# A convolution kernel on TensorE: two planes of each early group moved two slots behind the other two

### What is the reference?

```python
t1 = p1_w * x                       # one weight per channel and row
t2 = x + t1
t4 = relu(x)
t5 = unfold(x, 3, 7, pad 1, 3)      # 21 taps
t7 = einsum('oc,nchw->nohw', p7_w, t4)
t8 = unfold(t7, 1, 5, dilation 3, pad 6)
t9 = x[:, :, None] - t8             # mean over the 5 taps: t12
t10 = einsum('ngihw,goi->ngohw', t2 in 4 groups, p10_w)
t11 = einsum('nck,nmk->ncm', t1, t5) / sqrt(h * w)
t13 = einsum('ncm,nmk->nck', t11, t10) / sqrt(c * 21)
out = maximum(t13, t9.mean(2))
```

### What was edited?

In the first image planes 0 and 3 of groups 0 to 3 run two slots behind planes 1 and 2, interleaved with those of the current group, and the fourth group's planes go to a fourth buffer laid over base. The order of the singles, of the box sums, of the copies of base and of the seeds of x follows; two p7 products move behind the first y times t1. The first sum plane is loaded and computed in one piece, and the difference plane of group 1 is made by GpSimd. t1 is multiplied two parts a slot. From image 1 on the order of the slots is as before. Left out of the diff are shifts of an index that follow from the two items fewer, and declarations.

```diff
...
         ps_p7 = bank("ps_p7")
         ps_t13 = bank("ps_t13")
-        early_p7 = {1: ps_t13, 3: ps_y[0][1]}
+        early_p7 = {1: ps_t13, 3: ps_y[0][1], 4: ps_t13}
         tail_p7 = {1: ps_y[2][0], 3: ps_y[2][1], 4: ps_y[0][1], 5: ps_y[2][0], 6: ps_t13}
         tail_t13 = [ps_y[0][0], ps_y[1][1], ps_y[2][1], ps_y[0][1], ps_y[2][0], ps_y[1][0], ps_t13, ps_p7]
...
         U_STEPS = 3
         BOX_STEPS = 3
-        def inner(b, planes):
-
-            return v_planes[:, b, planes, 1:1 + BLOCKS_IN, :]
+
+        v_fourth = base[:, 3:8, :].rearrange("p h c -> p (h c)")[:, 0:4 * BLOCKS_PAD * PAIRS].rearrange(
+            "p (v j r) -> p v j r", v=4, j=BLOCKS_PAD)
+
+        def v_of(u):
+
+            if u == LATE - 1:
+                return v_fourth
+            return v_planes[:, u if u < LATE else (u + 2) % 3]
+
+        def inner(u, planes):
+
+            return v_of(u)[:, planes, 1:1 + BLOCKS_IN, :]
         def wait(eng, s, value):
             if value > 0:
...
             def load_group(u):
                 if u >= UNITS:
                     return
-                wait(sp, v_ready, 3 * (u - 3) + 3)
+                if u == 3:
+                    sp.wait_ge(early_ready, 2)
+                    sp.wait_ge(outer_ready, 2)
+                elif u == 4:
+                    sp.wait_ge(early_ready, 4)
+                    sp.wait_ge(outer_later, 1)
+                else:
+                    wait(sp, v_ready, 3 * (u - 5) + 3)
                 for order in range(2):
-                    first = 0
-                    if u == 0 and order == BACK:
-
-                        first = FIRST_BLOCKS
-                        sp.dma_start(xw[:, 0, BACK, :, 0:first], x_conv[0, 0, BACK, :, :, 0:first]).then_inc(xw_part, 16)
-                    sp.dma_start(xw[:, u % 3, order, :, first:], x_conv[u // GROUPS, u % GROUPS, order, :, :, first:]
-                                 ).then_inc(xw_loaded[u % 3][order], 16)
+                    sp.dma_start(xw[:, u % 3, order], x_conv[u // GROUPS, u % GROUPS, order]).then_inc(
+                        xw_loaded[u % 3][order], 16)
             def load_natural(n, f):
                 wait(sp, t2_ready, 8 * (n - 1) + 2 * f + 2)
...
                 nc.gpsimd.tensor_tensor(u[:, U_2], u[:, U_1], u[:, U_2], ALU.subtract).then_inc(u_later, 1)
             nc.gpsimd.memset(v_planes[:, :, :, 0:BLOCKS_PAD:BLOCKS_PAD - 1, :], 0.0).then_inc(edges_zeroed, 1)
-            pool.wait_ge(v_ready, 3)
+            nc.gpsimd.memset(v_fourth[:, :, 0:BLOCKS_PAD:BLOCKS_PAD - 1, :], 0.0).then_inc(edges_zeroed, 1)
+            pool.wait_ge(early_ready, 4)
             weights(2)
-            pool.wait_ge(v_ready, 9)
+            nc.gpsimd.tensor_tensor(inner(1, V_3), xw[:, 1, BACK, 1, :, 1:PAIRS + 1], xw[:, 1, BACK, 1, :, 0:PAIRS],
+                                    ALU.subtract).then_inc(outer_later, 1)
             weights(3)
             pool.wait_ge(small_loaded, SMALL)
             nc.gpsimd.tensor_scalar_add(p1_plus[:], p1_sb[:], 1.0).then_inc(p1_plus_ready, 1)
             for q in range(8):
-                pool.wait_ge(m_done, 2 + q // 3)
+                pool.wait_ge(m_done, 1 + q // 2)
                 t1_part(0, q)
             for n in range(1, N_IMG):
...
                 if n == 0 and h < 5:
                     if h == 3:
                         act.wait_ge(y_turned, 2 * GROUPS)
-                    else:
-                        wait(act, base_ready, h - 1)
+                    elif h > 1:
+                        act.wait_ge(base_ready, h // 2)
                 elif n < LAST or h == 0:
                     act.wait_ge(base_ready, i)
                 elif h in (1, 3):
...
                     return
                 act.wait_ge(p7_done, 8 * n + h + 1)
                 wait(act, stored[h], 16 * n)
+                if n == 0 and h == 3:
+                    act.wait_ge(m_done, LATE)
                 copy(base[:, h, :], p7_bank(n, h)[:]).then_inc(base_ready, 1)
             def t2_half(n, h):
...
             copy_two(3)
             relu(0, 1)
             t2_half(0, 1)
+
+            copy_two(4)
+            relu(0, 2)
             base_half(0, 0)
             seed_x(0, 2)
+            seed_x(0, 3)
             base_half(0, 1)
-
-            copy_two(4)
-            seed_x(0, 3)
-            relu(0, 2)
+            seed_x(0, 4)
             t2_half(0, 2)
+            relu(0, 3)
             base_half(0, 2)
-            seed_x(0, 4)
             base_half(0, 3)
-            relu(0, 3)
             t2_half(0, 3)
             scale_a(0)
             base_half(0, 4)
...
                 x1, _ = second_rows(u, FRONT)
                 if u == 0:
                     nc.vector.tensor_tensor(inner(u, V_2), x1, x2, ALU.subtract).then_inc(early_ready, 1)
-                    x1, _ = second_rows(0, BACK)
-                    _, x2 = first_rows(0, BACK)
-                    for blocks, loaded in ((slice(0, FIRST_BLOCKS), xw_part),
-                                           (slice(FIRST_BLOCKS, BLOCKS_IN), xw_loaded[0][BACK])):
-                        dve.wait_ge(loaded, 16)
-                        nc.vector.tensor_tensor(inner(0, V_1)[:, blocks], x1[:, blocks], x2[:, blocks],
-                                                ALU.add).then_inc(early_ready, 1)
                 else:
                     low(u, early_ready)
-                    dve.wait_ge(xw_loaded[u][BACK], 16)
-                    sum_plane(u, early_ready)
-
-            def early_difference(u, steps):
-                x1, x3 = second_rows(u, BACK)
-                nc.vector.tensor_tensor(inner(u, V_3), x3, x1, ALU.subtract).then_inc(v_ready, steps)
+                dve.wait_ge(xw_loaded[u][BACK], 16)
+                sum_plane(u, early_ready)
             def low(u, ready):
                 b = u % 3
                 second = first_rows(b, FRONT)[1].unsqueeze(1).broadcast_to([P, 2, BLOCKS_IN, PAIRS])
-                nc.vector.tensor_tensor(inner(b, slice(V_0, V_2 + 1)), xw[:, b, FRONT, :, :, 0:PAIRS], second,
+                nc.vector.tensor_tensor(inner(u, slice(V_0, V_2 + 1)), xw[:, b, FRONT, :, :, 0:PAIRS], second,
                                         ALU.subtract).then_inc(ready, 1)
             def sum_plane(u, ready):
                 b = u % 3
-                nc.vector.tensor_tensor(inner(b, V_1), second_rows(b, BACK)[0], first_rows(b, BACK)[1],
+                nc.vector.tensor_tensor(inner(u, V_1), second_rows(b, BACK)[0], first_rows(b, BACK)[1],
                                         ALU.add).then_inc(ready, 1)
             def planes_low(u):
                 if u >= UNITS:
                     return
                 dve.wait_ge(xw_loaded[u % 3][FRONT], 16 * (u // 3 + 1))
-                wait(dve, m_done, u - 2)
+                if u >= LATE:
+                    dve.wait_ge(m_done, u - 2 - (u < LATE + 3))
                 low(u, v_ready)
             def planes_high(u):
...
                 dve.wait_ge(xw_loaded[b][BACK], 16 * (u // 3 + 1))
                 sum_plane(u, v_ready)
                 x1, x3 = second_rows(b, BACK)
-                nc.vector.tensor_tensor(inner(b, V_3), x3, x1, ALU.subtract).then_inc(v_ready, 1)
+                nc.vector.tensor_tensor(inner(u, V_3), x3, x1, ALU.subtract).then_inc(v_ready, 1)
             def seeds(u):
...
             weights(1)
             early_planes(1)
             x0, x2 = first_rows(0, FRONT)
-            nc.vector.tensor_tensor(inner(0, V_0), x0, x2, ALU.subtract).then_inc(v_ready, 1)
-            early_difference(0, 2)
+            nc.vector.tensor_tensor(inner(0, V_0), x0, x2, ALU.subtract).then_inc(outer_ready, 1)
+            x1, x3 = second_rows(0, BACK)
+            nc.vector.tensor_tensor(inner(0, V_3), x3, x1, ALU.subtract).then_inc(outer_ready, 1)
             seeds(0)
-            early_difference(1, 3)
             planes_low(2)
             planes_high(2)
-            turn_y(0)
             seeds(1)
             planes_low(3)
             planes_high(3)
-            box_pairs(0, 0)
-
-            turn_y(1)
+            turn_y(0)
+
             seeds(2)
-            box_fours(0, 0)
             planes_low(4)
             planes_high(4)
-
-            turn_y(2)
+            turn_y(1)
+
             seeds(3)
-            box_last(0, 0)
             planes_low(5)
             planes_high(5)
-            box_pairs(0, 1)
-            box_fours(0, 1)
-
+            turn_y(2)
+
+            seeds(4)
+            box_sums(0, 0)
             turn_y(3)
-            seeds(4)
-            box_last(0, 1)
+            box_sums(0, 1)
             planes_low(6)
             planes_high(6)
             box_sums(0, 2)
...
                 return u_planes[rows, u % GROUPS, plane, at:at + width]
             def data_of(rows, u, plane, block):
-                return v_planes[rows, u % 3, plane, block:block + BLOCKS, :].rearrange("p j r -> p (j r)")
+                return v_of(u)[rows, plane, block:block + BLOCKS, :].rearrange("p j r -> p (j r)")
```

(83 more changed lines are left out.)

### What did one profiled run look like?

How to read it: one execution, slowest core, us unless ns; L and a number is a source line. 1 busy time by engine, 2 the same in 40 slices (tenths; PEclk the granted TensorE clock), 3 DMA queues, 4 the chain that set the end, 5 groups by cost and what they waited for, 6 DMA issues and landing times.

```text
span 393.4 us, 10249 instructions
## 1 busy us (share of the span) xinstructions
PE 384.3 (98%) x4034; PEld 170.1 (43%) x4034; DVE 328.0 (83%) x396; ACT 253.9 (65%) x721; POOL 88.5 (22%) x76
## 2 busy tenths in 40 slices
PE   6999999999999999999999999999999999999996
PEld 3222383433833337333563336433383333732383
DVE  6889977999898896888968889688878889688645
ACT  2263548777677682776746774667727768277790
POOL 0335303322022221222022220222202222122300
PEclk9999999999999999999999999999999999999999
DMA  8999218684776946777567846679377783453115
GB/s 296 406 406 408 68 36 353 223 287 162 267 244 247 327 138 238 275 245 249 192 222 253 291 158 210 224 258 334 114 255 246 244 317 109 148 204 107 56 56 213
DMA packets 29248, 89.37 MB, mean 227 GB/s; under 512 B 3344, under 2 KB 4368, under 8 KB 29200
## 3 DMA queue, kind: packets, MB, share of 16 engines
q1 hardware_dynamic: 29200, 88.72, 63.8%
HBM read 71.93 MB, written 16.78 MB: 225 GB/s over the span
## 4 chain that ended last, share of the span: by engine, by line
PE 92%; DVE 5%; DMA 1%; issue 1%; SPq 0%; DVEq 0%
PE ps_y L783 40%; PE ps_y L867 15%; PE ps_t L805 12%; PE ps_p L805 12%; PE ps_y L794 9%; DMA xw<-x_conv 1%; PE ps_y L1020 1%; PE ps_y L805 1%; DVE box L609 1%; DVE yT L591 1%; DVE v_planes L546 1%; DVE box L618 1%; DVE ps_y L578 0%; PE ps_p L917 0%; DVE v_planes L552 0%
## 5 line engine op out<-in xcount | busy, mean ns | idle before, releaser
L783 PE MATMUL ps_y<-v_planes,u_planes 64*64 64x512 f32 x1536 | 192.2, 595 | 3.0 <-DVE v_planes L531 1.7
L264 POOL TENSOR_TENSOR t1T<-t1T,p1T_sb 128x512 f32<-128x512 f32 x64 | 82.9, 1317 | 268.6 <-PE ps_y L794 235.3
L368 ACT ACTIVATE t<-xn,p_plus 128x64 f32<-128x64 f32 x512 | 128.0, 334 | 0.0
L805 PE MATMUL ps_t<-t,aT 64*64 64x512 f32 x440 | 113.2, 590 | 0.2
L805 PE MATMUL ps_p<-box,p_fifth 64*64 64x512 f32 x440 | 113.1, 589 | 0.3 <-DVE box L618 0.3
L783 PEld LDWEIGHTS ps_y<-v_planes,u_planes 64*64 64x64 f32 x1536 | 57.3, 132 | 119.3 <-issue 104.4
L591 DVE STREAM_TRANSPOSE yT<-ps_y 128x512 f32<-128x512 f32 x64 | 42.0, 695 | 36.5 <-PE ps_y L794 36.5
L296 ACT ACTIVATE base<-ps_p 128x512 f32<-128x512 f32 x57 | 34.0, 597 | 57.7 <-PE ps_p L805 56.9
L867 PEld LDWEIGHTS ps_y<-t1T,yT 128*128 128x128 f32 x512 | 57.8, 192 | 6.5 <-issue 6.5
L867 PE MATMUL ps_y<-t1T,yT 128*128 128x128 f32 x512 | 59.3, 277 | 0.0
L625 DVE TENSOR_TENSOR base<-ps_t,base 128x512 f32<-128x512 f32 x56 | 38.4, 686 | 11.6 <-PE ps_t L805 11.3
(11 more groups left out here) (58 smaller groups left out, 170.1 us busy)
## 6 DMA issues: line engine op xcount, KB each, us to landing
xw<-x_conv SPq DMA_DIRECT2D x63, 561.0 KB, 6.6
xn<-x_nat SPq DMA_DIRECT2D x32, 512.0 KB, 4.5
t1T<-x_pix SPq DMA_DIRECT2D x32, 512.0 KB, 5.0
out<-base SPq DMA_DIRECT2D x63, 256.0 KB, 4.8
u_planes<-w_tiles SPq DMA_DIRECT2D x4, 336.0 KB, 6.7
xw<-x_conv SPq DMA_DIRECT2D x1, 297.0 KB, 5.5
xw<-x_conv SPq DMA_DIRECT2D x1, 264.0 KB, 5.5
out<-base SPq DMA_DIRECT2D x2, 128.0 KB, 2.0
```

The costliest lines, as they stand in the source:

```text
L264: nc.gpsimd.tensor_tensor(part, part, p1T_sb[:, e, :].unsqueeze(1).broadcast_to([P, 4, C]), ALU.mult).then_inc(t1_ready, 1)
L368: last = nc.scalar.activation(t2[:, h, W * r:W * (r + 1)], xn[:, f, at:at + W], ACT.Copy, scale=p1_plus[:, 8 * h + r:8 * h + r + 1])
L783: last = nc.tensor.matmul(dst[TILE * pair:TILE * pair + TILE, :], weights_of(rows_of(half), u, weights, TILE * k, TILE), data_of(rows_of(h ...
L805: last = nc.tensor.matmul(dst[cols, 0:data.shape[-1]], weights[rows, cols], data[rows, :], start=start, stop=False, skip_group_check=True)
```

### How fast was the old version?

| | |
|---|---|
| time, median of 3 | 395.27 us (395.0 to 395.29) |
| the profiled execution, time / span | 395.21 / 393.4 us |
| TensorE (PE) matmul busy | 384.3 us, 98% |
| VectorE (DVE) busy | 328.0 us, 83% |
| ScalarE (ACT) busy | 253.9 us, 65% |
| GpSimd (POOL) busy | 88.5 us, 22% |
| granted TensorE clock | 1.00 of full speed |
| chain that ended last | PE 92%, DVE 5%, DMA 1% |
| moved by DMA | 89.37 MB, mean 227 GB/s |

### What was predicted before the run?

TensorE, busy 384 of 393 us, was taken as the bound. Removed waits (-0.7 us) and added ones (+0.3, +0.3, +1.2, +1.2) summed to +2.3 us: 397.6 us, range 396.2 to 398.8.

### What happened to the run time?

The edit hardly moved the run time (-0.16%).

| | before | after |
|---|---|---|
| time, median | 395.2 us (394.19 to 395.52, 14 runs) | 394.35 us (393.88 to 394.94, 14 runs) |
| ratio | 1 | 0.9984 (95%: 0.9977 to 0.999) |
| span of the profiled execution | 393.4 us | 392.6 us |
| PE busy / DVE busy | 384.3 / 328.0 us | 382.3 / 328.4 us |

What follows compares the result with a forecast made beforehand.

Steps and rivals of the forecast that it cites:

- The step that failed: First image on TensorE: matmuls run at the same rate as later, so the change only removes or adds waits; no matmul work goes.
- Three waits for the transposes: Slots 3, 4 and 5: each waits about 0.4 us for the PSUM set of planes 0 and 3, +1.2 us.
- aT late behind t2 on ScalarE: Tail of the first image: aT, for which group 6 waits, comes only after the t2 half; +1.2 us with x's seed wait.
- The planes of group 2, wanted 3 us earlier: Second slot loses 12 matmul pairs (3 us), so the third group's planes are wanted near 17.1, sum ready at 17.86; +0.3 us.
- The two removed waits: TensorE's waits for the first box sum (0.28 us) and the seeds of group 4 (0.44 us) go: -0.7 us.
- a way to 394.7 us: Strongest opposite case: transposes and aT come while TensorE's queue drains, only the removed waits count; no chance of its own.
- a first sum plane 0.3 us later for being unbroken: Kernel start: VectorE makes a whole plane (0.71 us) after the data lands, where only the second half was left; about +0.3 us.
- the stretch from 60 us on as unchanged: TensorE has no idle time from 60 to 350 us, so all of the +2.3 us reaches the end.

### Why was the prediction wrong?

The change was forecast to cost 2.3 us and gained 0.85.

**The step that failed.** The forecast said that the first image's matmuls run at the same rate as later, so that a change there can only remove waits or add them. That was wrong, and the trace of before showed it. Before the change a block of 48 dense rows (24 products) took 6.09 us in the first image, and after it 5.38 us:

```profile
27.08 6.09 PE L783 MATMUL ps_y<-v_planes,u_planes 64*64 64x512 f32 x48
```

The same trace had the faster rate a little later, in slot 6:

```profile
64.26 2.77 PE L783 MATMUL ps_y<-v_planes,u_planes 64*64 64x512 f32 x24
66.84 0.60 PE L805 MATMUL ps_p<-box,p_fifth 64*64 64x512 f32 x2
```

These 24 rows take 2.58 us from their start to the next one's, where half of a block in the first image took 3.05. The cause is a wait inside TensorE's own program. The last third of a set of 12 dense products waits until the second third is done. With nothing else between them TensorE runs empty and loses about 0.3 us, twice a slot. The weight loads of the kernel before, in its slot 2, show it:

```profile
21.85 0.21 PEld L783 LDWEIGHTS ps_y<-v_planes,u_planes 64*64 64x64 f32 x8 [0.96 <-PE ps_y L783]
22.78 0.21 PEld L783 LDWEIGHTS ps_y<-v_planes,u_planes 64*64 64x64 f32 x8 [0.72 <-DVE ps_y L581]
...
24.81 0.21 PEld L783 LDWEIGHTS ps_y<-v_planes,u_planes 64*64 64x64 f32 x8 [0.97 <-PE ps_y L783]
25.99 0.24 PEld L794 LDWEIGHTS ps_y<-v_planes,u_planes 32*32 32x32 f32 x32 [0.97 <-PE ps_y L783]
```

The rows at 21.85 and 24.81 are the last thirds of the two sets, each held for the second third; the row at 22.78 waits for VectorE's seeds, and the singles at 25.99 wait for the last dense product. The row of matmuls (19.81, 6.09 us) shows no idle time in all this, nor does the busy share of 98%. Planes 0 and 3 of a group two slots back have their seeds ready, so their products can go between. With the same order but each wait put right behind the third it waits for, the kernel took 396.19 us; with the two sets run apart it took 396.17; the change takes 394.35. In the traces the sets run apart cost 0.63 us a slot, 2.53 us from slot 2 to slot 8 for eight such waits.

This is the main cause. From the first dense row to slot 6, and less the idle times that the timelines show ahead of TensorE's rows, the kernel before took 51.67 us and the change 48.95: 2.72 us are saved, where the forecast had nothing. That nearly pays for the waits that the change adds. By the program the change takes seven such waits out of this stretch (nine before, two after), which at 0.32 us each is an estimate of 2.2 us; the other 0.5 us no run separates. Some of it is the two smaller stops above: with its idle time left out, a slot took 7.27 us before, 7.17 in the kernel that runs apart, which lacks these stops, and 6.53 in the change. What the 0.3 us of a wait consist of (the end of the last product, the signal, the start of the next) was not measured either.

The Trainium skill says of single matmuls ("TensorE: Matmul & The Clock Gate", Step-by-step, ⑤ NX overlap) that one that stands alone can't hide its drain, while in a stream the drain lies under the next one's fill. The traces here agree in kind: a product that is waited for costs 0.3 us more than one in a stream.

**The waits that the change adds.** The forecast had them all, one of them too small.

- Three waits for the transposes, since a unit now ends one set of singles before its PSUM set is wanted: forecast 0.4 us each, measured 0.39 each. Right.
- aT late behind t2 on ScalarE: forecast 1.2 us, measured 1.02 us ahead of slot 6 and 0.30 us in it. Right to 0.1 us. With t2 part 3 moved ahead of the two copies of base the kernel took 392.49 us and both were gone; only 0.25 us came back as a longer slot 7.
- The planes of group 2, wanted 3 us earlier: forecast 0.3 us, measured 1.16. The estimate used VectorE's durations from before, 0.71 us for a plane. After the change it took 1.18, and the pair ahead of it 2.20 us, beside GpSimd, whose weights and difference plane had moved there. With GpSimd held until those planes were made, the sum plane took 0.71 us again and the wait was 0.76. The seeds, of whose two inputs one lies in PSUM, took 0.69 and 0.70 us beside GpSimd (at 13.38 and 14.11 in the trace after), as elsewhere.
- The two removed waits (0.28 and 0.44 us) went as forecast.

The forecast also named a way to 394.7 us, 0.35 us from what was measured: that the waits for the transposes and for aT would hide. They did not hide, they were all there (0.39 us three times, and 1.02). That this number comes near is luck.

**The start.** The forecast had a first sum plane 0.3 us later for being unbroken. One transfer of the whole let VectorE begin its plane at 7.38 us in the trace after, where the second of two let it begin at 7.86. TensorE began at 8.21 instead of 8.39. Done alone on the kernel before, the unbroken load gave 394.45 against 394.9 us, with an interval (0.9982 to 1.0005) that leaves a small gain open and does not reach the forecast loss of 0.3 us (1.0008).

**Where the last 0.85 us come from.** The hidden waits of TensorE on itself and the added ones for other engines nearly cancel: from the first dense row to slot 7 the kernels differ by 0.2 us (62.24 before, 62.45 after). The rest was not in the forecast at all, which took the stretch from 60 us on as unchanged since TensorE has no idle time there: slot 7 took 11.02 us before and 10.17 after. Before the change GpSimd multiplied the first t1 parts of image 1 beside VectorE's planes of unit 7. Timeline of GpSimd, before and then after:

```profile
64.64 3.60 POOL L264 TENSOR_TENSOR t1T<-t1T,p1T_sb 128x512 f32<-128x512 f32 x2 [17.83 <-DMA t1T<-x_pix]
```

```profile
68.55 6.20 POOL L278 TENSOR_TENSOR t1T<-t1T,p1T_sb 128x512 f32<-128x512 f32 x4 [20.62 <-DMA t1T<-x_pix]
```

The planes of unit 7 are made from 65.3 us on. Before, they took 1.77 and 1.79 us beside GpSimd; after, 1.28 and 0.72, because GpSimd came 4 us later. It came later because its pixels did: the load queue issues a part of image 1's x ahead of them and holds it for t2 part 3 of image 0, which ended at 56.3 us before and 60.1 after, and the issue came at 56.3 and 60.1. That link is read from traces and the program and was not run by itself. Three traces bear it out: GpSimd began 7.0 to 7.1 us after the issue of its pixels, at 64.64 after 57.65 before the change, at 68.55 after 61.44 with it, and at 65.85 after 58.84 where t2 part 3 was moved ahead. What was run is its effect: with GpSimd's parts alone put a slot later, the kernel before took 394.33 us (ratio 0.9982, 0.9973 to 0.9991) and its slot 7 took 9.86 us. One maximum moved ahead in VectorE's order, with GpSimd left where it was, did nothing (394.98 us). The Trainium skill states the rule behind this in "SBUF — State Buffer", section "Who interferes with whom": an operation of VectorE with two SBUF inputs contends with one of GpSimd that reads SBUF. The planes and box sums have two SBUF inputs each, and the traces agree: 0.72 becomes 1.79 us.

So the sum of the forecast, +2.3 us, lacked -2.7 us for TensorE's waits on itself and -0.85 us for slot 7, was 0.86 us short on group 2's planes and 0.1 us on aT, and had the start the wrong way by 0.5 us (0.3 later forecast, 0.18 earlier in the traces). Together that is -0.8 us, as measured.

### What carries over to other kernels?

- A busy matmul row is not a full rate. Divide a block's time by its instructions, compare the same block elsewhere in the trace, and look in the weight loads for a gap that "PE" ended: here 0.97 us of idle weight loading, 0.3 us lost, for a wait on the engine's own last product. Put independent products between a product and the wait for it.
- When an operation of VectorE is placed at a new time, take its duration with GpSimd beside it: here 0.72 us against 1.18 to 1.79 for the same plane. A late load can be a gain if it moves GpSimd off the busy stretch.
- A wait of TensorE removed is nearly all won in a kernel with TensorE at 98%: of 1.32 us, 0.25 came back in the next slot, and of the 0.40 us taken off the wait for group 2's planes 0.38 reached the end.

### What did the runs show of the hardware that was not expected?

In the profiled execution of the kernel before with GpSimd's t1 parts later, the first dense block of 24 rows took 4.76 us where others took 3.12, after an idle time of 2.11 us. Busy time and granted clock by window (us; PE, PEld, DVE, ACT, POOL busy; granted TensorE clock; DMA share; GB/s):

```profile
8.00:10.00 2.00, 1.46 (x8) 0.61 (x12) 1.46 (x4) 0.00 (x0) 0.00 (x0) 0.62 1.03 422
10.00:12.00 2.00, 2.00 (x12) 0.28 (x4) 1.76 (x3) 1.15 (x2) 0.00 (x0) 0.53 1.03 419
12.00:14.00 2.00, 1.83 (x28) 0.39 (x24) 1.67 (x3) 0.00 (x0) 0.25 (x1) 1.00 1.01 413
```

The granted clock was 0.62 and 0.53 in the first two windows, so mostly the lower of the two levels, and full from 12 us on. In the trace of before the wait ahead of the dense block was 1.74 us and the granted clock stayed at 1.00. The cost there was 1.6 us, twice what the whole change gains; whether the longer idle time ahead of the block is the reason was not tried. Two other executions with a mean clock under 1 were long as well: 396.87 us (0.995) against a median of 394.45 with the unbroken load, and 398.32 us (0.996) against 396.19 with the waits put early.
